# Splitting expert weights in four stretches, with a shorter load in layer 1 and a sigmoid and gate product kept in PSUM

### What is the reference?

```python
# layer 0, per expert
h = relu(x @ W1[e] + b1[e])              # 256 -> 1024
y = h @ W2[e] + b2[e]                    # 1024 -> 256
# layer 1, top 4 of 8 experts
gate_up = x @ gate_up_proj.T + bias      # 256 -> 2 * 512
gate, up = jnp.split(gate_up, 2, axis=-1)
gate = jnp.minimum(gate, 7.0)
up = jnp.clip(up, -7.0, 7.0)
act = (up + 1.0) * gate * sigmoid(1.702 * gate)
y = act @ down_proj.T + bias             # 512 -> 256
```

### Which lines change?

GpSimd splits an expert's weights in four stretches, hi and lo for each: columns 0 to 1024, 1024 to 2048, and the second product's columns in two halves. `split_done` counts stretches. TensorE waits for two of them before the first product of an expert and for all four before its second product. In layer 1 only the first 3072 columns are loaded and split. The sigmoid's output and the product of gate and sigmoid go to PSUM banks 6 and 7, where they had gone to `probsT` and `gate_s` in SBUF.

```diff
@@ -52,6 +52,10 @@
 W2AT = KD * WIDE
 WCOLS = W2AT + 8 * D
 BCOLS = WIDE + D
+USED = tuple(W2AT + k * D for k in KH)
+STRETCHES = tuple((0, WIDE, W2AT, W2AT + (u - W2AT) // 2, u) for u in USED)
+PARTS = 4
+FIRST_PARTS = 2
 EPS = 1e-5
 GROUPS = ((0, 4), (4, 8), (8, NCH))
 
@@ -172,7 +176,6 @@
         wkv = probs[:, 1, 0:2 * KD * D].rearrange("p (w k n) -> p w k n", w=2, k=KD)
         gate_s = probs[:, 1, 0:512]
         up_s = probs[:, 1, 512:1024]
-        sig_s = probsT[:, 0:512]
         GH = SC // 2
         hT_hi = sb("hT_hi", [P, WIDE], R32)
         hT_lo = sb("hT_lo", [P, WIDE], R32)
@@ -346,6 +349,7 @@
                 pieces.append((c, h, n))
                 h += n
         SCORE_BANK, PT_BANK = 2, 5
+        SIG_BANK, GLU_BANK = 6, 7
         full = H // HPB
         rest = H - full * HPB
 
@@ -498,25 +502,30 @@
             def all_made():
                 pool.wait_ge(small_made, made[0])
 
-            def load_raw(e):
-
-                pool.dma_start(raw[:, :], tile_of(a["weights"][bass.ds(e, 1)])
+            def load_raw(e, l):
+
+                pool.dma_start(raw[:, 0:USED[l]],
+                               tile_of(a["weights"][bass.ds(e, 1), :, 0:USED[l]])
                                ).then_inc(raw_loaded, 16)
 
-            def split(slot, e):
+            def split(slot, e, l):
 
                 gate(pool, bias_loaded, e * 16)
                 pool.dma_start(w_bias[0:2, slot, :].bitcast(F32), split_bias[:, bass.ds(e, 1), :]
                                .rearrange("h a n -> h (a n)")).then_inc(bias_loaded, 16)
                 gate(pool, raw_loaded, (e + 1) * 16)
-                pool.tensor_scalar(w_hi[:, slot, :], raw[:, :], 1.0, 1.0, ALU.mult,
-                                   ALU.mult).then_inc(hi_done, 1)
-                gate(pool, hi_done, e + 1)
-                gate(pool, bias_loaded, (e + 1) * 16)
-                pool.tensor_tensor(w_lo[:, slot, :], raw[:, :], w_hi[:, slot, :].bitcast(F32),
-                                   ALU.subtract).then_inc(split_done, 1)
-
-            load_raw(0)
+                for part in range(PARTS):
+                    cols = slice(STRETCHES[l][part], STRETCHES[l][part + 1])
+                    pool.tensor_scalar(w_hi[:, slot, cols], raw[:, cols], 1.0, 1.0, ALU.mult,
+                                       ALU.mult).then_inc(hi_done, 1)
+                    gate(pool, hi_done, e * PARTS + (part + 1))
+                    if part == FIRST_PARTS - 1:
+                        gate(pool, bias_loaded, (e + 1) * 16)
+                    pool.tensor_tensor(w_lo[:, slot, cols], raw[:, cols],
+                                       w_hi[:, slot, cols].bitcast(F32),
+                                       ALU.subtract).then_inc(split_done, 1)
+
+            load_raw(0, 0)
             make(pool.memset(vals[:, :, :, :], 1.0))
             make(pool.memset(head_mask[:, :], 1.0))
             make(pool.memset(block_mask[:, :, :], 1.0))
@@ -657,25 +666,25 @@
                         after = read(LOAD, 2, LAYERS * E - 1)
                         for slot in range(2):
                             with pool.If(flags[slot]):
-                                split(slot, nxt)
-                                gate(pool, split_done, nxt + 1)
-                                load_raw(after)
+                                split(slot, nxt, l)
+                                gate(pool, split_done, nxt * PARTS + PARTS)
+                                load_raw(after, l)
                                 pool.nop()
                 expert_steps(pool, l, step)
 
             attention(0)
             pool.wait_ge(bias_stored, 32)
-            split(0, 0)
-            pool.wait_ge(split_done, 1)
-            load_raw(1)
-            split(1, 1)
-            pool.wait_ge(split_done, 2)
-            load_raw(2)
+            split(0, 0, 0)
+            pool.wait_ge(split_done, PARTS)
+            load_raw(1, 0)
+            split(1, 1, 0)
+            pool.wait_ge(split_done, 2 * PARTS)
+            load_raw(2, 0)
             pool.wait_ge(table_ready, 1)
             experts(0)
-            split(1, E + 1)
-            pool.wait_ge(split_done, E + 2)
-            load_raw(E + 2)
+            split(1, E + 1, 1)
+            pool.wait_ge(split_done, (E + 2) * PARTS)
+            load_raw(E + 2, 1)
             attention(1)
             pool.wait_ge(table_ready, 2)
             experts(1)
@@ -796,7 +805,7 @@
                             if h and n:
                                 row_part(n)
                             need(act, gate_done, t.at * 2 + (h + 1))
-                            act.activation(sig_s[:, half], gate_s[:, half], ACT.Sigmoid,
+                            act.activation(ps[:, SIG_BANK, half], gate_s[:, half], ACT.Sigmoid,
                                            scale=1.702).then_inc(sig_done, 1)
                     if n and not (t and l == 1):
                         row_part(n)
@@ -1199,15 +1208,15 @@
                             if h and n:
                                 row_low(n)
                             need(dve, sig_done, T + 1)
-                            dve.tensor_tensor(gate_s[:, half], gate_s[:, half],
-                                              sig_s[:, half], ALU.mult).then_inc(glu_done, 1)
+                            dve.tensor_tensor(ps[:, GLU_BANK, half], gate_s[:, half],
+                                              ps[:, SIG_BANK, half], ALU.mult).then_inc(glu_done, 1)
                             if h == 0:
 
                                 need(dve, hT_ready, t.at + HBASE[1])
                             need(dve, glu_done, T + 1)
                             dve.scalar_tensor_tensor(
                                 out=hid[:, half], in0=up_s[:, half], scalar=1.0,
-                                in1=gate_s[:, half], op0=ALU.add, op1=ALU.mult
+                                in1=ps[:, GLU_BANK, half], op0=ALU.add, op1=ALU.mult
                             ).then_inc(glu_hid, 1)
                     if n:
                         if not (t and l == 1):
@@ -1474,10 +1483,11 @@
                         hidden_transposes(h_t, range(early))
                     if y_t:
 
+                        pe.wait_ge(split_done, experts_of[s - 2] * PARTS + (l * E + 1) * PARTS)
                         second_product(y_t, y_slot)
                     if t:
 
-                        pe.wait_ge(split_done, expert + (l * E + 1))
+                        pe.wait_ge(split_done, expert * PARTS + (l * E * PARTS + FIRST_PARTS))
                     if h_t:
                         hidden_transposes(h_t, range(early, KH[l]))
                     if t:
```

### What does the profiler show before the change?

One profiled execution on the slowest core, in us unless ns is written; L12 is line 12 of the kernel. 1 busy time (PEld: TensorE's weight loads), 2 busy tenths in 40 slices (PEclk: granted clock), 3 DMA queues, 4 the chain that ended last, 5 costly groups with the idle time before them and its releaser, 6 DMA issues.

```text
span 1378.5 us, 29029 instructions
## 1 busy us (share of the span) xinstructions
PE 1076.6 (78%) x6610; PEld 936.2 (68%) x6611; DVE 812.1 (59%) x2157; ACT 414.4 (30%) x910; POOL 529.2 (38%) x631
## 2 busy tenths in 40 slices
PE   1799993499799899648999735979978898689940
PEld 1788882488789799537888624768867776577730
DVE  3468777333223233557778647676777667767645
ACT  0345450133223233114445301323323232223310
POOL 5135446436461653422556634151152313531110
PEclk8799995699989999859899858989999899889985
DMA  7011111513222222231222232121112211221137
GB/s 211 12 32 56 46 44 47 198 36 109 81 91 98 89 97 93 38 107 39 90 90 93 79 102 79 51 84 51 45 43 89 96 46 37 89 100 43 40 111 270
DMA packets 62540, 112.17 MB, mean 81 GB/s; under 512 B 19240, under 2 KB 48424, under 8 KB 60245
## 3 DMA queue, kind: packets, MB, share of 16 engines
q0 software_dynamic: 13424, 64.85, 13.0%
q1 hardware_dynamic: 40932, 38.73, 9.9%
q10 hardware_dynamic: 8064, 7.38, 1.6%
HBM read 72.68 MB, written 38.24 MB: 80 GB/s over the span
## 4 chain that ended last, share of the span: by engine, by line
PE 57%; DVE 22%; issue 6%; ACT 5%; DMA 4%; POOL 4%; SPq 1%; DVEq 1%; POOLq 1%; ACTq 0%
PE ps L1295 37%; PE ps L1453 6%; DVE probs L1208 5%; PE ps L1362 5%; DVE probs L1202 4%; PE ps L1426 2%; DVE probs L1195 2%; PE ps L1287 2%; ACT probsT L799 2%; POOL w_lo L516 2%; DMA x<-attended 2%; PE ps L1319 1%; PE ps L1331 1%; PE ps L1386 1%; PE ps L1442 1%
## 5 line engine op out<-in xcount | busy, mean ns | idle before, releaser
L644 POOL DMA_INDIRECT results<-ysb,y_at x110 | 107.5, 977 | 498.7 <-ACT ysb L777 417.2
L1179 DVE TENSOR_TENSOR hT_lo<-ps,hT_hi 128x512 fp32r<-128x512 f32 x149 | 99.5, 689 | 222.0 <-ACT hT_hi L783 222.0
L1295 PE MATMUL ps<-w_hi,xT_hi 128*128 x440 | 189.7, 431 | 2.9 <-DVE xT_lo L1162 2.9
L1295 PE MATMUL ps<-w_hi,hT_hi 128*128 x596 | 180.7, 303 | 3.6 <-DVE hT_lo L1179 3.5
L1295 PE MATMUL ps<-w_lo,xT_hi 128*128 x440 | 178.6, 406 | 0.0
L1295 PE MATMUL ps<-w_hi,xT_lo 128*128 x440 | 178.0, 404 | 0.0
L1295 PE MATMUL ps<-w_lo,hT_hi 128*128 x596 | 170.5, 286 | 0.0
L1295 PE MATMUL ps<-w_hi,hT_lo 128*128 x596 | 170.3, 286 | 0.0
L1453 PE MATMUL ps<-ident,probs 128*128 128x128 f32 x596 | 103.1, 288 | 85.2 <-DVE probs L1208 60.4
L516 POOL TENSOR_TENSOR w_lo<-raw,w_hi 128x4096 fp32r<-128x4096 f32 x16 | 142.4, 8899 | 5.2 <-POOL w_hi L512 4.2
L1453 PEld LDWEIGHTS ps<-ident,probs 128*128 128x128 f32 x596 | 67.4, 144 | 103.6 <-DVE probs L1208 79.7
(11 more groups left out here) (188 smaller groups left out, 2296.0 us busy)
## 6 DMA issues: line engine op xcount, KB each, us to landing
raw<-in_weights POOLq DMA_DIRECT2D x17, 2048.0 KB, 8.4
xm<-dispatched SPq DMA_DIRECT2D x110, 132.0 KB, 2.1
raw<-results SPq DMA_DIRECT2D x16, 512.0 KB, 4.5
attended<-x ACTq DMA_DIRECT2D x32, 128.0 KB, 1.7
ysb<-results SPq DMA_DIRECT2D x16, 256.0 KB, 2.8
xt<-in_x SPq DMA_DIRECT2D x16, 128.0 KB, 2.1
x2in<-attended SPq DMA_DIRECT2D x16, 128.0 KB, 2.1
x<-attended SPq DMA_DIRECT2D x16, 128.0 KB, 5.0
```

What stands on the lines that cost most here:

```text
L644: pool.indirect_dma_start(out=results[l], out_offset=bass.IndirectOffsetOnAxis(ap=y_at[:, t.slot8:t.slot8 + 1], axis=0), in_=y[:, t.slot8, ...
L1179: dve.tensor_tensor(hT_lo[:, h * SC:(h + 1) * SC], ps[:, 3 + h, :], hT_hi[:, h * SC:(h + 1) * SC].bitcast(F32), ALU.subtract).then_inc(hT_ ...
L1295: mm = pe.matmul(out, lhs, rhs, start=start and n == 0 and m == 0, stop=stop and n == len(terms) - 1 and m == 2)
```

### What were the times without the change?

| | |
|---|---|
| time, median of 3 runs | 1381.06 us (1378.3 to 1381.27) |
| profiled execution, its own time | 1380.08 us |
| its span in the trace | 1378.5 us |
| PE busy | 1076.6 us (78%) |
| DVE busy | 812.1 us (59%) |
| ACT busy | 414.4 us (30%) |
| POOL busy | 529.2 us (38%) |
| mean granted clock of TensorE | 0.884 |

### What happened to the run time?

New time over old: 0.9428, so faster.

The changed kernel takes 1301.32 us (median of 4 executions, 1297.63 to 1304.43) against 1380.48 us before: ratio 0.9428, 95% interval 0.940 to 0.9456. The profiled execution took 1297.63 us with a span of 1296.0 us and a mean granted clock of 0.898 (before 0.884).

A forecast was written before the change was run, and what follows sets the result against it. The prediction took TensorE to set the pace in layer 1's expert stage until a split runs on GpSimd. Savings of 68 + 14 + 4 = 86 us gave 1295 us, range 1282 to 1315.

The forecast's parts named there:

- The main cause: Layer 1's expert stage: DVE operations on two SBUF operands stand still until GpSimd's instruction is done; one hid product lasts 9.00 us.
- Layer 1's expert stage: Chain of 504.3 us against 428 for 71 steps of 6.03; six splits cost about 68 us, 11 each, which goes.
- That PSUM would cost nothing in an undisturbed step: Layer 1's expert stage: undisturbed step of 6.03 us; the forecast sum held no cost for PSUM operands.
- The rival: Layer 1: hid product stands still all the same; only shorter splits help, 6 x 3.1 = 19 us, about 1344 us; chance 7%.
- The worst case: Hid product still held and PSUM doubling three serial operations in 71 tiles, up to 90 us more: some 1395 us.
- Layer 0: Three TensorE waits for w_lo, 17.9 us together; waiting for two of four stretches saves some 6 us less each: about 14.
- The keys of layer 1: The split beside layer 1's keys holds DVE for 12.6 us and shrinks by a quarter: 3 to 4 us saved.

### Why was the prediction right, and where one term was not?

The forecast was 1295 us, range 1282 to 1315, and 1301.32 us were measured. The saving was put at 68 us in layer 1's expert stage, 14 in layer 0's and 4 at layer 1's keys.

**The main cause.** VectorE's operations with two SBUF inputs stand still while GpSimd runs an instruction that reads SBUF, and layer 1's gate and hid products (the product of gate and sigmoid, and the one with `up` that makes `hid`) were two such operations on the path to TensorE's transposes. In each of the stage's six splits the held ones, one or two, lasted 8.6 to 13.2 us together, the longest 9.06 us, where an undisturbed one takes 0.42. With the sigmoid's output and the gate product in PSUM each has one SBUF input, and they pass: that edit alone, GpSimd's instructions no shorter, took the kernel from 1383.87 to 1316.33 us. Of 142 hid products the longest was 9064 ns before and is 423 ns after; TensorE's waits for them in the stage fell from 60.4 to 3.2 us, with the whole change and with that edit alone. The page "SBUF — State Buffer" of the Trainium skill, section "Who interferes with whom", says that a VectorE instruction with two SBUF inputs contends with a GpSimd instruction that reads SBUF, and that one with at most one SBUF input does not, outside the modes that use both ports. By that rule the trace agrees: with only the sigmoid in PSUM the gate product never took over 424 ns, and the hid product, still with two SBUF inputs, up to 7775.

**Layer 1's expert stage: 68 us forecast, 69.1 measured** (507.4 to 438.3 us). The size was taken from the stage's length less 71 undisturbed steps of 6.03 us, not from the stalls' own durations. That counted the slower matmuls behind each stall too: the same 2341 matmuls are busy for 424.5 us instead of 437.1, at a granted clock of 0.99 instead of 0.93 of full speed.

**That PSUM would cost nothing in an undisturbed step: right.** The sigmoid takes 389 ns into PSUM (418 into SBUF), the gate product 428 (424), the hid product 421 (425), and the step stays at 6.02 us.

**The rival, 1344 us if the hid product stood still all the same because it still reads and writes SBUF:** it fell, since one SBUF input and an SBUF output are not enough to be held. But its price was wrong as well. It counted the shorter splits of layer 1 as 6 x 3.1 us and left out that a held operation gets through at each end of a GpSimd instruction. With stretches, partial waits and 3072 columns, but both products in SBUF, the kernel took 1332.15 us against 1383.87, and TensorE's wait for the hid product was 21.0 us where whole instructions made it 60.4. The two remedies treat the same stalls: 67.5 us by PSUM alone, 51.7 by the rest alone, 79.2 together. The worst case, some 1395 us, does not follow from its own terms: 1344 and up to 90 us for products that PSUM makes slower give 1434. Neither part came about.

**Layer 0: 14 us forecast, 8.3 measured. This term was mis-sized.** The prediction took some 6 us off each of TensorE's three waits for `w_lo`, 17.9 us in all, since TensorE was to wait for two of four stretches. It also read the middle change of expert wrongly, as three steps of 7.33 us with 5 us lost. ScalarE's copy of the second product, one per step, starts there at 364.43, 371.76 and 391.66 us, so TensorE took two steps and lost 12.6 of the 27.2 us.

Two of the waits (3.4 and 4.0 us) went altogether. The middle one was 10.6 us and stayed 9.8, although TensorE then waited for half a split (7.2 us) instead of a whole one (12.7). Before, the split had begun 2.2 us ahead of TensorE's arrival; after, it began 2.6 us behind it. What the term left out is that the split could start later against TensorE than before.

The start had been set by TensorE: before the change the chain goes from its matmuls at 361.34 us to a store of results and the split. After it, GpSimd set the start: from the first split after the stage's start, at 304.0 us, to the end of this wait, at 381.6, the chain runs through GpSimd's splits and its stores of results. Counted from the start of that first split, TensorE, which no longer lost 3.4 us at an earlier change of expert, arrived 4.1 us earlier (67.8 instead of 71.9 us), and the split began 0.7 us later (70.4 instead of 69.7), as four stretches made each split 14.5 us long where one pair of instructions took 12.9. With two stretches, 13.5 us a split, it began after 68.6 us, and the wait was 7.2 us. So what was won at one change of expert was partly waited out at the next. With four stretches and all four waited for, TensorE's waits in layer 0 were 22.5 us and the kernel took 1320.45 us against 1383.87.

**The keys of layer 1: 3 to 4 us forecast, 4.1 measured** (30.6 to 26.5). The size came out, but not in the way forecast, and that is luck. The prediction had the split beside the keys, and with it VectorE's standstill of 12.6 us, shrink by a quarter. But this split takes 13.2 us after the change (569.01 to 582.22) and took 13.5 before (574.27 to 587.73), 1.0 of it a wait for the bias; a split of 3072 columns beside the expert stage takes 11.5. VectorE's operations slip in between GpSimd's instructions, and by the times of the trace GpSimd then waits for them in its turn; no run took this apart. An instruction on 512 columns for `w_lo` takes 1.86 us where it takes 1.28 undisturbed, and a VectorE operation that started 0.06 us ahead of it ends 0.74 us after its start:

```profile
577.73 0.80 DVE L875 TENSOR_TENSOR key_hi<-kT_hi,head_mask 128x616 fp32r<-128x616 f32 x1
577.79 1.86 POOL L524 TENSOR_TENSOR w_lo<-raw,w_hi 128x512 fp32r<-128x512 f32 x1 [0.18 <-POOL w_hi L519]
...
578.45 1.86 DVE L875 TENSOR_TENSOR key_lo<-kT_lo,head_mask 128x616 fp32r<-128x616 f32 x1
```

VectorE's excess over undisturbed durations at the keys fell from 11.7 to 7.6 us.

**Not forecast:** 3.1 us more ahead of layer 0's experts. The second load of weights is issued at 243.85 instead of 240.62 us, and the store of zero rows that the first tile waits for lands 7.96 us after its start instead of 4.13; GpSimd then waits 8.95 us for those weights instead of 7.67. The store goes with the stretches: it took 4.1 and 4.5 us in the two kernels with whole splits and other edits, 6.6 with two stretches and 7.9 to 8.1 in all three with four. That the two transfers meet is an argument from their times. Layer 1's attention, router and table are 3.3 us shorter, but this does not follow the edits: the part took 215.5 us with whole splits and only the sigmoid in PSUM, and 218.7 with everything but PSUM, where it is 218.7 before and 215.4 after. The two cancel, and the sum of 86 us became 79.2 in the medians, 82.5 in the profiled spans.

### What carries over to other kernels?

Look at the largest and the mean duration of a VectorE instruction beside its median: an instruction of 0.42 us that sometimes takes 9 is held by another engine, and the profile books that as busy time, not as a wait. Give each operation that must run beside GpSimd at most one SBUF input (PSUM for the other), and keep GpSimd's instructions short where that can't be done; both together are worth little more than PSUM alone for those stalls (69.1 against 65.5 us in layer 1's expert stage). One SBUF input is not always enough: a cast with one was held here too. Where a helper engine works without a pause, any overhead that cutting its work adds delays the next piece of it, and what the main engine wins at one wait comes back at the following one.

### What did the runs show of the hardware that was not expected?

- One cast from SBUF to SBUF is held up, with its one input, and another is not. A cast of 128 x 77 fp32 at the start of layer 1's keys took 3.30 us beside a split and 0.20 us without one; the cast of one element per partition for `y_at` took 0.15 us in the midst of a 9.0 us `w_lo` instruction (at 847.77 us with PSUM alone).
- A held operation gets through wherever one GpSimd instruction ends and the next follows: in the gaps of 0.18 to 0.29 us ahead of `w_lo`, and also where the trace shows no gap (with everything but PSUM, `w_lo` ends at 1038.54, the record of the next `w_hi` starts at 1038.50, and the held hid product ends at 1038.82). That next `w_hi` takes 0.79 us where it takes 0.62 undisturbed. Four stretches over fewer columns, without PSUM, already took two thirds of TensorE's waits for the hid product away (60.4 to 21.0 us).
- Cutting costs GpSimd time: 1.05 us for 1024 columns of `w_hi` and 2.39 for `w_lo`, so 13.8 us for four of each, where 4096 columns at once took 3.64 and 8.95, 12.6 in all.
